# An FFN kernel with an adapter in front: five PSUM banks for y, two for transposes, and VectorE's work placed anew

## The chip, the cores and the metric

One Trainium2 chip, one core. Times are device microseconds of one execution; the kernel before has three timed runs and one profiled execution. In the views, PE is TensorE, PEld its weight loads, DVE VectorE, ACT ScalarE, POOL GpSimd, SP SyncE (it issues nearly all transfers), and PEq, SPq and the like are the sequencers of the engines.

## The reference, cut to what matters

Sixteen batches of 512 tokens with 512 features. The adapter takes one of eight profiles for each batch, then an FFN of 1536 hidden features with quantised weights and activations follows. The scale of each activation quantisation is taken from the largest magnitude in the whole tensor, so nothing of a step can be quantised before all sixteen batches are through the step before it.

```python
# adapter, profile_ids gives one profile for each batch
z = relu(einsum('bsh,bhk->bsk', x, Wd) + bd)          # 512 -> 128
y = x + einsum('bsk,bkh->bsh', z, Wu) + bu            # 128 -> 512
h = (y - mean(y)) * rsqrt(var(y) + 1e-5) * g + b
# FFN
h = act_qdq(h)                                        # scale = max|h| / 32767
up, gate = act_qdq(h @ dq(w_up).T), act_qdq(h @ dq(w_gate).T)
gate = act_qdq(gate * sigmoid_u16(gate))
out = x + act_qdq(gate * up) @ dq(w_down).T
```

`dq` rounds each block of 32 weights to 4 bits with a scale of its own.

## The kernel before

Five engines run five instruction streams, ordered by hand and tied by semaphores. All tiles lie at fixed places in SBUF (`hmem`, `wgs`) and in PSUM, which has eight banks of 128x512 f32.

**Adapter (`z_mm`, `y_mm`, `transposes` on TensorE).** Per batch: z of 128x512 from the transposed input (four f32 matmuls, eight records in the trace) into bank 0; relu on ScalarE (`relu`); y as four tiles of 128 tokens, each a bias matmul (L1673) and an f32 matmul (L1675), into banks 1, 2, 3 in turn; VectorE adds x to each tile and takes its statistics (`stats`, L1138 and L1142); GpSimd computes the reciprocal standard deviation (`rstd`, L681); VectorE derives the shift (`shifts`, L1166); ScalarE normalises the four tiles (`norm`, L743); TensorE transposes them, sixteen pieces into banks 4 to 7, one bank for each of four feature tiles (L1683); ScalarE evicts the four with gain and bias of the profile (`evac_h`, L751). `reduce_h` (L1170) takes the largest magnitude of a finished batch, 128x2048. TensorE's order is z of batch b+1, y of b, transposes of b-1; ScalarE's is relu b+1, upper halves of a gate unit, evictions of b-1, norm of b.

**Gate weights, beside the adapter.** Block maxima of 1 MB pieces (`block_maxima`, three of them), scales (`scales_first`, `scales_second`), their way through HBM (`spill_gate_scales`), and then six units of weights. A unit is loaded by nine transfers, eight of which spread rows of scales over 32 partitions each (`load_gate_unit`, after batch 3, 4, 5, 6, 7 and 9), quantised by VectorE (`unit_quant`, L1098 and L1100), summed by GpSimd (`gate_sums`, L651 to L656), and split into f16 upper halves by ScalarE (`gate_upper`, L724 and L725) and lower halves by VectorE (`gate_lower`, L1115 and L1116). From unit 2 on the load waits for the lower halves of an earlier unit (`unit_free`). VectorE quantises unit d in batch 4 + d (unit 5 in batch 10) and takes its lower halves one batch later. Its order in a batch was:

```python
for b in range(B - 1):
    stats(b)
    if b >= 2:
        reduce_h(b - 2)
    shifts(b)
    ...
    if b in split_at:
        gate_lower(split_at[b])
    if b in quant_at:
        unit_quant(quant_at[b])
```

**SyncE's queue.** After y of batch b it loads x transposed, down weights of b+3, up weights and bias of b+2, and, behind the transposes and evictions of b-1, x and the column of b+3; then a unit. The transposed x of batch 13 also waits for the quantisation of unit 5, since it lands where a unit buffer was.

**FFN.** Gate products by a Strassen-like scheme (L1768 to L1770, first `first_copy` at L799), up products (L1723 to L1725), then the down projection in pairs of batches (L1839 to L1841): seven products 4, 1, 7, 2, 6, 5, 3 of a pair, ScalarE's `carry_out` (L988) copying three of them into `carry`, and four quadrants of the output. In a quadrant x is first increased by a `carry` (`pad`, L710, on GpSimd), then the product is scaled and added (`result`, L1569, on VectorE), then stored. VectorE also quantises (`quant_o`, L1512), takes lower halves (`lower_o`, L1517) and combines (`combine_o`, L1560) for the next pair. Product 4 waits for the result of quadrant c22, whose bank it takes.

Of the kernel before, what the change touches and what calls it, by code (L numbers as in the profile page):

```python
# [6 lines left out]
ALU = mybir.AluOpType  # L7
# [40 lines left out]
def adaln_ffn(nc, x, xT, ids, wd_dn, wu_dn, upb, cols, wnat, wtr, wgu, out):  # L48
# [9 lines left out]
    with ExitStack() as ctx:  # L58
# [95 lines left out]
        def z_place(b):  # L154
            return ptr + 3 if b == 1 else pz
# [74 lines left out]
        pz, py, ptr = 0, [1, 2, 3], 4  # L230
# [56 lines left out]
        split_at = {b + 1: d for b, d in quant_at.items()}  # L287
        unit_load_at = {3: 0, 4: 1, 5: 2, 6: 3, 7: 4, 9: 5}
# [29 lines left out]
        pads = ("c11", "c21", "c22", "c12")  # L318

# [32 lines left out]
        def _(sp):  # L352
# [46 lines left out]
            def load_wd(b):  # L399
                p = profile(b)  # L400
                sp.dma_start(wdn[wd_place(b)], wd_dn[bass.ds(p, 1)].rearrange("a p (k n) -> p (a k) n", n=KB)).then_inc(in_z[wd_place(b)], 16)

            def load_col(b):
                p = profile(b)
                sp.dma_start(col[b % 4], cols[bass.ds(p, 1)].rearrange("a p n -> p (a n)")).then_inc(in_c[b % 4], 16)

            def load_y(b):
                p = profile(b)
                sp.dma_start(wup[b % 2], wu_dn[bass.ds(p, 1)].rearrange("a p n -> p (a n)")).then_inc(in_y[b % 2], 16)
                if b == 0:  # L410
# [47 lines left out]
            load_x_in(1)  # L458
            load_col(2)
            load_x_in(2)  # L460
            load_blocks(0, 0, [0, 1])


            for b in range(B):
                if b + 3 < B:
# [8 lines left out]
                    load_wd(b + 3)  # L474
# [3 lines left out]
                if b + 3 < B:  # L478
# [3 lines left out]
                    load_col(b + 3)  # L482
# [152 lines left out]
        def _(pool):  # L635
# [76 lines left out]
            for i in range(1, B // 2):  # L712
                pad(i, "c11")
                pad(i, "c21")
                pad(i, "c22")
# [1211 lines left out]
```

## Time and profile before

| | us |
|---|---|
| runs | 1636.64, 1639.46, 1639.56; median 1639.46 |
| profiled execution | 1642.21, its span 1640.4 |
| TensorE busy | 1589.3 (97%) |
| VectorE busy | 1364.4 (83%) |
| ScalarE busy | 973.2 (59%) |
| GpSimd busy | 208.2 (13%) |
| mean granted clock of TensorE | 0.982 of full speed |
| transfers | 372.96 MB, 227 GB/s over the span |
| first gate product | starts 226.28 |

A row of the timeline gives start and duration in us, engine, line, operation, what it writes and reads, and in brackets the idle time before it and what ended that. Busy shares over the whole span mix stages: the adapter (to 226 us) has other limits than the products. [...] A DMA share of 1 means that all 16 DMA engines are busy; values slightly above it are how full engines show.

### The profile page before, as it was taken

The numbers are of one execution on the slowest core, as the hardware profiler recorded it, in microseconds if no ns is written. First come the engines' busy times: TensorE is split into PE (matmuls) and PEld (weight loads), VectorE is DVE, ScalarE is ACT, GpSimd is POOL, SyncE is SP. The second block draws the span as 40 slices with busy tenths as digits, with TensorE's granted clock in tenths as the row PEclk, the third lists the DMA queues.
The fourth block names the chain that finished last, engine by engine and source line by source line (L and its number), as shares of the span: only waits on it lengthen the run. The fifth ranks groups of instructions, "written<-read, shape, count | busy, mean of one in ns | idle before, by whom it ended". The sixth has DMA issues, their size and how long they took to land.

```text
span 1640.4 us, 19248 instructions
## 1 busy us (share of the span) xinstructions
PE 1589.3 (97%) x7038; PEld 718.6 (44%) x7038; DVE 1364.4 (83%) x1503; ACT 973.2 (59%) x767; POOL 208.2 (13%) x162
## 2 busy tenths in 40 slices
PE   8878989999999999999999999999998999999999
PEld 3334444444444444444444444444443444444444
DVE  4888888898889987699888888888769989999972
ACT  2555666333333322598878778777587686767630
POOL 0022100000011000041221211100000221322121
PEclk8978999999999999999999999999999999999999
DMA  9698503552556665688877777777797666756611
GB/s 352 232 296 262 200 1 130 205 180 119 190 170 196 207 231 200 242 316 271 273 262 257 264 260 262 258 254 252 275 351 288 236 244 244 282 218 256 243 65 52
DMA packets 111437, 372.96 MB, mean 227 GB/s; under 512 B 12850, under 2 KB 19826, under 8 KB 91906
## 3 DMA queue, kind: packets, MB, share of 16 engines
q1 hardware_dynamic: 102642, 355.23, 62.7%
q10 hardware_dynamic: 8720, 16.78, 2.7%
q8 instruction: 42, 0.69, 0.2%
q14 instruction: 33, 0.27, 0.1%
HBM read 225.60 MB, written 146.37 MB: 227 GB/s over the span
## 4 chain that ended last, share of the span: by engine, by line
PE 80%; DVE 8%; DMA 5%; issue 3%; ACT 3%; POOL 1%; SPq 1%; DVEq 0%; ACTq 0%; POOLq 0%
PE psum L1723 10%; PE psum L1725 10%; PE psum L1724 10%; PE psum L1768 9%; PE psum L1769 9%; PE psum L1770 9%; PE psum L1839 6%; PE psum L1840 6%; PE psum L1841 6%; PE psum L1675 3%; PE psum L1660 2%; DVE wgs L1512 2%; DMA hmem<-s_scr 2%; DMA hmem<-up_scr 2%; POOL hmem L710 1%
## 5 line engine op out<-in xcount | busy, mean ns | idle before, releaser
L1723 PE MATMUL psum<-hmem 128*128 128x512 f16 x768 | 291.1, 379 | 0.0
L1725 PE MATMUL psum<-hmem 128*128 128x512 f16 x768 | 291.1, 379 | 0.0
L1724 PE MATMUL psum<-hmem 128*128 128x512 f16 x768 | 291.1, 379 | 0.0
L1768 PE MATMUL psum<-hmem,wgs 128*128 128x512 f16 x672 | 255.4, 380 | 3.5 <-ACT hmem L799 2.5
L1769 PE MATMUL psum<-hmem,wgs 128*128 128x512 f16 x672 | 255.4, 380 | 0.0
L1770 PE MATMUL psum<-hmem,wgs 128*128 128x512 f16 x672 | 255.3, 380 | 0.0
L1839 PE MATMUL psum<-hmem 128*128 128x512 f16 x532 | 203.1, 382 | 8.4 <-ACT hmem L988 4.4
L1840 PE MATMUL psum<-hmem 128*128 128x512 f16 x532 | 202.9, 381 | 0.0
L1841 PE MATMUL psum<-hmem 128*128 128x512 f16 x532 | 202.7, 381 | 0.0
L1223 DVE CUSTOM_DVE_ANT_0 hmem<-psum,hmem 128x512 f32<-128x512 f32 x192 | 127.6, 687 | 41.6 <-PE psum L1770 38.4
L1415 DVE TENSOR_REDUCE umax<-hmem 128x2048 f32 (+1 forms) x47 | 107.4, 2286 | 44.6 <-ACT wgs L898 39.8
L772 ACT ACTIVATE hmem<-psum 128x2048 f32<-128x2048 f32 x47 | 88.1, 1874 | 76.4 <-PE psum L1725 76.4
L939 ACT ACTIVATE wgs<-hmem,K 128x2048 int16<-128x2048 f32 x48 | 95.3, 1996 | 55.3 <-DMA hmem<-up_scr 29.9
L1245 DVE TENSOR_REDUCE gabs<-hmem 128x1 f32<-128x1024 f32 x96 | 112.6, 1214 | 3.3
L1723 PEld LDWEIGHTS psum<-hmem 128*128 128x128 f16 x768 | 75.2, 98 | 90.9 <-issue 0.5
L1725 PEld LDWEIGHTS psum<-hmem 128*128 128x128 f16 x768 | 75.2, 98 | 90.6
L1724 PEld LDWEIGHTS psum<-hmem 128*128 128x128 f16 x768 | 75.2, 98 | 90.5
L877 ACT ACTIVATE wgs<-hmem,K 128x2048 int16<-128x2048 f32 x48 | 95.5, 1990 | 13.4 <-DVE hmem L1406 7.1
L1768 PEld LDWEIGHTS psum<-hmem,wgs 128*128 128x128 f16 x672 | 65.9, 98 | 85.1 <-issue 4.1
L1770 PEld LDWEIGHTS psum<-hmem,wgs 128*128 128x128 f16 x672 | 65.9, 98 | 79.7 <-issue 0.8
L1769 PEld LDWEIGHTS psum<-hmem,wgs 128*128 128x128 f16 x672 | 65.8, 98 | 79.1 <-issue 0.7
L1560 DVE TENSOR_TENSOR hmem<-hmem 128x2048 f16<-128x2048 f16 x61 | 85.3, 1424 | 15.1 <-PE psum L1841 15.0
(217 smaller groups left out, 2602.7 us busy)
## 6 DMA issues: line engine op xcount, KB each, us to landing
gate_scr<-hmem SPq DMA_DIRECT2D x48, 1024.0 KB, 5.0
hmem<-gate_scr SPq DMA_DIRECT2D x48, 1024.0 KB, 7.3
hmem<-up_scr SPq DMA_DIRECT2D x48, 1024.0 KB, 6.9
up_scr<-hmem SPq DMA_DIRECT2D x47, 1024.0 KB, 4.7
hmem<-xT_in SPq DMA_DIRECT2D x16, 1024.0 KB, 6.7
hmem<-x_in SPq DMA_DIRECT2D x16, 1024.0 KB, 8.0
wgs<-g_scr SPq DMA_DIRECT2D x32, 512.0 KB, 7.5
hmem<-xT_in SPq DMA_DIRECT2D x32, 512.0 KB, 4.8
```

Source lines behind the costliest of these rows:

```text
L1223: V.tensor_tensor_reduce(view[:, at * S:(at + 1) * S], bank[:, g, :], view[:, copy_at * S:(copy_at + 1) * S], 1.0, 0.0, ALU.add, ALU.max, ...
L1245: V.tensor_reduce(gabs[:, col_:col_ + 1], g_raw[n % 2][:, g, u, :], AX.X, ALU.max, apply_absolute_value=True).then_inc(g_abs, 1)
L1415: V.tensor_reduce(umax[:, bass.ds(n, 1)], raw[h], AX.X, ALU.max, apply_absolute_value=True)
L1723: T.matmul(half[m % 2][:, o, :], hi, ah, start=(kt == 0), stop=False)
L1724: T.matmul(half[m % 2][:, o, :], hi, al, start=False, stop=False)
L1725: last = T.matmul(half[m % 2][:, o, :], lo, ah, start=False, stop=(kt == HK - 1))
L1768: T.matmul(bank[:, g, :], hi, mh, start=first, stop=False, skip_group_check=chained)
L1769: T.matmul(bank[:, g, :], hi, ml, start=False, stop=False, skip_group_check=chained)
L1770: last = T.matmul(bank[:, g, :], lo, mh, start=False, stop=(kt == 1), skip_group_check=chained)
L1839: T.matmul(bank[:, g, :], hi, mh, start=first, stop=False, skip_group_check=chained)
L1840: T.matmul(bank[:, g, :], hi, ml, start=False, stop=False, skip_group_check=chained)
L1841: last = T.matmul(bank[:, g, :], lo, mh, start=False, stop=end, skip_group_check=chained)
```

## The change

Five groups of edits.

1. PSUM: y has banks 1 to 5, transposes have banks 6 and 7 in turn (tile kt into bank 6 + kt % 2), z of batch 1 goes into bank 7. `y_mm` waits for adds five tiles back instead of three, `transposes` for the eviction two tiles back instead of four.
2. VectorE: `reduce_at` says after which batches' stats the reductions come: none in batches 5 to 8, two in batch 12, three in 13 and three in 14. `gate_lower`, or else the first reduction, stands between stats and shifts. The three block maxima come in batches 0, 1 and 2.
3. First loads: batch by batch, with up weights directly behind down weights and column. ScalarE writes the bias parts to HBM and reads the rows of batches 0 and 1. One profile value is read for several loads. TensorE computes y(0) ahead of z(1).
4. TensorE: 14 fillers ahead of the transposes of batch 15.
5. Down projection: the additions of `pad` move from GpSimd into `result` on VectorE, and ScalarE's `carry_out` waits for them in the order of the results.

```diff
@@ z_place and the banks
-            return ptr + 3 if b == 1 else pz
+            return ptr + 1 if b == 1 else pz
...
-        pz, py, ptr = 0, [1, 2, 3], 4
+        pz, py, ptr = 0, [1, 2, 3, 4, 5], 6
...
+        reduce_at = {3: (0,), 4: (1,), 9: (2,), 10: (3,), 11: (4,), 12: (5, 6), 13: (7, 8, 9), 14: (10, 11, 12)}
@@ SyncE, first loads
             load_xT(0)
             sp.wait_ge(ids_in, 16)
-            load_wd(0)
-            load_col(0)
-            load_xT(1)
-            load_wd(1)
-            load_col(1)
-            sp.wait_ge(bias_ok, 1)
-            sp.dma_start(b_scr, bias_part).then_inc(bias_out, 16)
-            load_x_in(0)
-            load_xT(2)
-            load_wd(2)
-            load_y(0)
-            load_y(1)
-            load_x_in(1)
-            load_col(2)
+            for b in range(3):
+                if b > 0:
+                    load_xT(b)
+                p = profile(b)
+                load_wd(b, p)
+                load_col(b, p)
+                if b < 2:
+                    load_wup(b, p)
+                    load_x_in(b)
+            load_blocks(0, 0, [0])
             load_x_in(2)
-            load_blocks(0, 0, [0, 1])
+            load_blocks(0, 0, [1])
 
 
             for b in range(B):
@@ GpSimd, down projection
-            def pad(i, kind):
-                q = 4 * i + kinds.index(kind)
-                pool.wait_ge(x_moved[q % XR], 32 * (q // XR) + 16)
-                pool.wait_ge(d_copy, 6 * (i - 1) + {"c11": 2, "c21": 4, "c22": 6, "c12": 6}[kind])
-                nc.gpsimd.tensor_tensor(xr[q % XR], xr[q % XR], carry[kind == "c21"], ALU.add).then_inc(d_add, 1)
...
@@ ScalarE
-                    nc.scalar.activation(hT[b][:, kt, :], psum[:, ptr + kt, :], ACT.Identity,
+                    nc.scalar.activation(hT[b][:, kt, :], psum[:, ptr + kt % 2, :], ACT.Identity,
...
+            act.wait_ge(bias_ok, 1)
+            act.dma_start(b_scr, bias_part).then_inc(bias_out, 16)
+            act.wait_ge(bias_out, 16)
+            for b in range(2):
+                act.dma_start(bup[b], b_scr[bass.ds(first_two[b], 1)].rearrange("a r n -> (a r) n")).then_inc(in_y[b], 16)
             relu(0)
...
                 if n == 0:
+                    wait(act, d_add, 4 * (i - 1) - 1)
+                if n == 1:
                     wait(act, d_add, 4 * (i - 1))
-                if n == 1:
-                    wait(act, d_add, 4 * (i - 1) - 2)
@@ VectorE
                 stats(b)
-                if b >= 2:
-                    reduce_h(b - 2)
+                if b in (1, 2):
+                    block_maxima(0, 0, b)
+                if b in split_at:
+                    gate_lower(split_at[b])
+                elif b in reduce_at:
+                    reduce_h(reduce_at[b][0])
                 shifts(b)
-                if b == 1:
+                if b == 0:
                     block_maxima(0, 0, 0)
                 if b == 2:
-                    block_maxima(0, 0, 1)
-                    block_maxima(0, 0, 2)
                     scales_first(0, 0, 1, 3)
                 if b == 3:
                     scales_second(0, 0, 1)
-                if b in split_at:
-                    gate_lower(split_at[b])
                 if b in quant_at:
                     unit_quant(quant_at[b])
+                for j in reduce_at.get(b, ())[b not in split_at:]:
+                    reduce_h(j)
...
+                dve.wait_ge(x_moved[q % XR], 32 * (q // XR) + 16)
+                dve.wait_ge(d_copy, 6 * (i - 1) + {"c11": 2, "c21": 4, "c22": 6, "c12": 6}[kind])
+                V.tensor_tensor(xr[q % XR], xr[q % XR], carry[kind == "c21"], ALU.add).then_inc(d_add, 1)
+                dve.wait_ge(d_add, done)
@@ TensorE
-                        wait(pe, y_added, 4 * b + t - 2)
+                        wait(pe, y_added, 4 * b + t - 4)
...
-                    wait(pe, h_evac, 4 * b + kt - 3)
+                    wait(pe, h_evac, 4 * b + kt - 1)
...
             z_mm(0)
-            z_mm(1)
             pe.wait_ge(const_ok, 3)
             y_mm(0)
+            z_mm(1)
...
+            pe.wait_ge(w_lo, 1)
+            for _ in range(14):
+                keep_busy(pz, wgs[:, 0, 0:P], wgs[:, 0, 0:S])
             pe.wait_ge(yn_half_ok, 1)
             transposes(B - 1)
```

VectorE from the last small operation of a batch's stats to the adds of the next, in batch 6, where lower halves (wgs from hmem or wgs, first waiting for `w_hi`) and a unit (waiting for `w_in`) meet. Before:

```order
L1160 SCALAR_TENSOR_TENSOR hmem<-hmem 128x4 [waits ag_done]
L1170 TENSOR_REDUCE hmax<-hmem 128x1 [waits h_evac]
L1166 SCALAR_TENSOR_TENSOR hmem<-hmem 128x4 [waits rstd_ok]
L1115 SCALAR_TENSOR_TENSOR wgs<-wgs 128x2x512 [waits w_hi]
L1116 TENSOR_TENSOR wgs<-wgs 128x2x384
L1098 TENSOR_TENSOR hmem<-hmem 128x1024 [waits w_in0]
L1100 TENSOR_TENSOR hmem<-hmem 128x2x512 [waits w_q]
L1138 TENSOR_TENSOR hmem<-psum,hmem 128x512 [waits y_done,in_x3]
```

and now:

```order
L1155 SCALAR_TENSOR_TENSOR hmem<-hmem 128x4 [waits ag_done]
L1110 SCALAR_TENSOR_TENSOR wgs<-wgs 128x2x512 [waits w_hi]
L1111 TENSOR_TENSOR wgs<-wgs 128x2x384
L1161 SCALAR_TENSOR_TENSOR hmem<-hmem 128x4 [waits rstd_ok]
L1093 TENSOR_TENSOR hmem<-hmem 128x1024 [waits w_in0]
L1095 TENSOR_TENSOR hmem<-hmem 128x2x512 [waits w_q]
L1133 TENSOR_TENSOR hmem<-psum,hmem 128x512 [waits y_done,in_x3]
```

The reduction has left the batch and the lower halves stand ahead of the shift.

VectorE at the end of batch 13's stats, up to the adds of batch 14. Before:

```order
L1160 SCALAR_TENSOR_TENSOR hmem<-hmem 128x4 [waits ag_done]
L1170 TENSOR_REDUCE hmax<-hmem 128x1 [waits h_evac]
L1166 SCALAR_TENSOR_TENSOR hmem<-hmem 128x4 [waits rstd_ok]
L1138 TENSOR_TENSOR hmem<-psum,hmem 128x512 [waits y_done,in_x2]
L1138 TENSOR_TENSOR hmem<-psum,hmem 128x512 [waits y_done]
```

and now:

```order
L1155 SCALAR_TENSOR_TENSOR hmem<-hmem 128x4 [waits ag_done]
L1165 TENSOR_REDUCE hmax<-hmem 128x1 [waits h_evac]
L1161 SCALAR_TENSOR_TENSOR hmem<-hmem 128x4 [waits rstd_ok]
L1165 TENSOR_REDUCE hmax<-hmem 128x1 [waits h_evac] x2
L1133 TENSOR_TENSOR hmem<-psum,hmem 128x512 [waits y_done,in_x2]
L1133 TENSOR_TENSOR hmem<-psum,hmem 128x512 [waits y_done]
```

Two more reductions stand before the adds; batch 14 reads alike.

## Rows read from the trace of the kernel before

**Rows 1.** Two stretches with unit loads: busy by engine, granted clock, DMA share, GB/s.
```profile
100.00:120.00 20.00, 16.24 (x48) 7.62 (x48) 14.67 (x24) 10.09 (x14) 5.07 (x7) 0.77 1.06 285
120.00:140.00 20.00, 17.34 (x53) 8.94 (x52) 16.91 (x29) 11.79 (x17) 4.86 (x6) 0.83 1.03 282
```

**Rows 2.** Waits, 0 to 226 us: who waited for whom, total, times, longest.
```profile
PE psum L1673 <- DVE hmem L1138: 21.3, 8, 4.5
```

**Rows 3.** VectorE in order of time: start, us, instruction, idle before it.
```profile
32.47 1.48 DVE L1138 TENSOR_TENSOR hmem<-psum,hmem 128x512 f32<-128x512 f32 x2 [1.33 <-PE psum L1675]
57.34 1.28 DVE L1138 TENSOR_TENSOR hmem<-psum,hmem 128x512 f32<-128x512 f32 x2
60.72 0.69 DVE L1138 TENSOR_TENSOR hmem<-psum,hmem 128x512 f32<-128x512 f32 x1 [1.50 <-PE psum L1675]
81.46 1.22 DVE L1098 TENSOR_TENSOR hmem<-hmem 128x1024 int16<-128x1024 f32 x1 [4.17 <-DMA hmem<-s_scr]
142.59 1.23 DVE L1098 TENSOR_TENSOR hmem<-hmem 128x1024 int16<-128x1024 f32 x1 [1.55 <-DMA hmem<-s_scr]
...
156.59 1.48 DVE L1138 TENSOR_TENSOR hmem<-psum,hmem 128x512 f32<-128x512 f32 x2 [0.70 <-PE psum L1675]
179.12 1.48 DVE L1138 TENSOR_TENSOR hmem<-psum,hmem 128x512 f32<-128x512 f32 x2 [1.70 <-PE psum L1675]
199.27 1.48 DVE L1138 TENSOR_TENSOR hmem<-psum,hmem 128x512 f32<-128x512 f32 x2 [1.74 <-PE psum L1675]
207.52 1.28 DVE L1138 TENSOR_TENSOR hmem<-psum,hmem 128x512 f32<-128x512 f32 x2
```

**Rows 4.** VectorE in order of time: the reduction of a batch.
```profile
151.54 2.28 DVE L1170 TENSOR_REDUCE hmax<-hmem 128x1 f32<-128x2048 f32 x1
```

**Rows 5.** TensorE in order of time, adapter and first gate product.
```profile
7.50 7.13 PE L1660 MATMUL psum<-hmem 128*128 128x512 f32 x16 [0.94 <-DMA hmem<-down_w]
17.79 1.00 PE L1673 MATMUL psum<-hmem,ones 3*128 3x512 bf16 x2 [3.16 <-issue]
18.72 3.78 PE L1675 MATMUL psum<-hmem 128*128 128x512 f32 x4
...
193.98 3.60 PE L1660 MATMUL psum<-hmem 128*128 128x512 f32 x8
197.51 0.60 PE L1673 MATMUL psum<-hmem,ones 3*128 3x512 bf16 x2
202.31 1.91 PE L1683 MATMUL psum<-ident,hmem 128*128 128x128 f32 x16
226.28 0.38 PE L1768 MATMUL psum<-hmem,wgs 128*128 128x512 f16 x1
```

**Rows 6.** ScalarE in order of time: table load, a unit's upper halves, evictions.
```profile
11.26 1.28 ACT L736 ACT_TABLE_LOAD   x1 [11.26 <-PE psum L1660]
86.96 1.06 ACT L724 ACTIVATE wgs<-hmem 128x1024 f16<-128x1024 f32 x1 [6.13 <-POOL hmem L656]
87.92 0.83 ACT L725 ACTIVATE wgs<-hmem 128x768 f16<-128x768 f32 x1
89.40 2.79 ACT L751 ACTIVATE hmem<-psum,hmem 128x512 f32<-128x512 f32 x4 [0.65 <-PE psum L1683]
```

**Rows 7.** Down projection, VectorE: order of time, and by shape with its mean.
```profile
1504.88 4.45 DVE L1512 SCALAR_TENSOR_TENSOR wgs<-wgs,K 128x2048 int16<-128x2048 int16 x1
1541.41 4.51 DVE L1560 TENSOR_TENSOR hmem<-hmem 128x2048 f16<-128x2048 f16 x2
L1512 DVE SCALAR_TENSOR_TENSOR wgs<-hmem,K,wgs 128x2048 int16<-128x2048 int16 x16 | 37.5, 2341 | 0.8 <-ACT wgs L939 0.8
```

**Rows 8.** Waits in the down projection, 1200 us to the end.
```profile
DVE hmem L1569 <- POOL hmem L710: 23.2, 7, 9.7
PE psum L1839 <- ACT hmem L988: 4.4, 5, 3.7
PE psum L1839 <- DVE hmem L1569: 1.0, 5, 0.3
```

More of the change, by code:

```diff
@@ L318, in adaln_ffn @@
         pads = ("c11", "c21", "c22", "c12")
+        results = ("c11", "c22", "c12", "c21")
         def out_count(i, kind):
@@ L473, in _ @@
                     load_xT(b + 3)
-                    load_wd(b + 3)
+                    p = profile(b + 3)
+                    load_wd(b + 3, p)
                 if b + 2 < B:
@@ L481, in _ @@
                     wait(sp, h_evac, 4 * b)
-                    load_col(b + 3)
+                    load_col(b + 3, p)
                 if b == 0:
@@ L704, in _ @@
             all_max(om_ok, 1, k("om"), k("oma"), oma_ok)
-            def pad(i, kind):
-                q = 4 * i + kinds.index(kind)
-                pool.wait_ge(x_moved[q % XR], 32 * (q // XR) + 16)
-                pool.wait_ge(d_copy, 6 * (i - 1) + {"c11": 2, "c21": 4, "c22": 6, "c12": 6}[kind])
-                nc.gpsimd.tensor_tensor(xr[q % XR], xr[q % XR], carry[kind == "c21"], ALU.add).then_inc(d_add, 1)
[L712 to L715, printed above, removed]
-                pad(i, "c12")
         @block.scalar
@@ L750, in evac_h @@
                     act.wait_ge(tr_done, 4 * b + kt + 1)
-                    nc.scalar.activation(hT[b][:, kt, :], psum[:, ptr + kt, :], ACT.Identity,
+                    nc.scalar.activation(hT[b][:, kt, :], psum[:, ptr + kt % 2, :], ACT.Identity,
                                          scale=c[:, kt:kt + 1], bias=c[:, 4 + kt:5 + kt]).then_inc(h_evac, 1)
+            act.wait_ge(ids_in, 16)
+            first_two = [act.value_load(ids_sb[0:1, b:b + 1], min_val=0, max_val=n_prof - 1) for b in range(2)]
+            act.wait_ge(bias_ok, 1)
[3 more added lines that the diff above has]
+                act.dma_start(bup[b], b_scr[bass.ds(first_two[b], 1)].rearrange("a r n -> (a r) n")).then_inc(in_y[b], 16)
             relu(0)
@@ L1137, in add @@
                     dve.wait_ge(y_done, 4 * b + t + 1)
-                    V.tensor_tensor(xin[r][:, t, :], psum[:, py[(4 * b + t) % 3], :], xin[r][:, t, :], ALU.add).then_inc(y_added, 1)
+                    V.tensor_tensor(xin[r][:, t, :], psum[:, py[(4 * b + t) % 5], :], xin[r][:, t, :], ALU.add).then_inc(y_added, 1)
                 def bn(t):
@@ L1565, in result @@
                 bank, k_ = {"c11": (z_bank, 2), "c22": (y_bank, 7), "c12": (w_bank, 3), "c21": (y_bank, 4)}[kind]
-                dve.wait_ge(d_add, 4 * (i - 1) + pads.index(kind) + 1)
+                done = 4 * (i - 1) + results.index(kind) + 1
+                dve.wait_ge(x_moved[q % XR], 32 * (q // XR) + 16)
+                dve.wait_ge(d_copy, 6 * (i - 1) + {"c11": 2, "c21": 4, "c22": 6, "c12": 6}[kind])
+                V.tensor_tensor(xr[q % XR], xr[q % XR], carry[kind == "c21"], ALU.add).then_inc(d_add, 1)
+                dve.wait_ge(d_add, done)
                 for g in parts:
@@ L1657, in z_mm @@
                 if b != 1:
-                    wait(pe, z_act, b)
+                    wait(pe, z_act, 1 if b == 2 else b)
                 for kt in range(HK):
@@ L1669, in y_mm @@
                 for first in range(0, ST, 2):
-                    two = [(t, py[(4 * b + t) % 3]) for t in (first, first + 1)]
+                    two = [(t, py[(4 * b + t) % 5]) for t in (first, first + 1)]
                     for t, bank in two:
-                        wait(pe, y_added, 4 * b + t - 2)
+                        wait(pe, y_added, 4 * b + t - 4)
                         T.matmul(psum[:, bank, :], ones[:, :], bup[r], start=True, stop=False)
@@ L1680, in transposes @@
                 for kt in range(HK):
-                    wait(pe, h_evac, 4 * b + kt - 3)
+                    wait(pe, h_evac, 4 * b + kt - 1)
                     for t in range(ST):
-                        last = T.transpose(psum[:, ptr + kt, t * P:(t + 1) * P],
+                        last = T.transpose(psum[:, ptr + kt % 2, t * P:(t + 1) * P],
                                            xin[b % 4][:, t, kt * P:(kt + 1) * P], ident[:, :])
@@ L1732, in ffn @@
                     pair_of_batches(i)
-            pe.wait_ge(w_lo, 1)
             for _ in range(24):
```

12 lines of the change are left out of this document (6 added, 6 removed).

## Prediction

> **What bounds the kernel now.** I read the stretches first, then the waits, then the timelines of VectorE and TensorE side by side. TensorE is busy for 97% of the span (the table above); what it loses it loses mostly in the adapter, which ends with the first gate product at 226.28 us [rows 5]. Three resources take turns there.
>
> Early and late in the adapter TensorE sets the pace: two batches from 179.12 to 199.27 us, 10.07 us for one [rows 3], made of z (193.98 to 197.51, 3.55), y (to 202.31, 4.8) and sixteen transposes (the rest, 1.7) [rows 5]. Between units 0 and 4 the DMA engines are full: share 1.06 and 1.03 at 285 and 282 GB/s [rows 1]. VectorE got unit 0 at 81.46 and unit 4 at 142.59 us, waiting for the transfer both times: 61.1 us for four batches, 15.3 each [rows 3]. The third is VectorE's order. [...]
>
> **The change part by part.**
>
> *Start.* x^T, down weights and up weights of batch 0 now come first, and ScalarE issues the bias rows. y(0) started at 17.79 after 3.16 us of idling [rows 5]. Sixteen z records took 7.13 us from 7.50 [rows 5], so z(0) alone ends near 11.1; the table load (1.28) and the relu (0.7, like an eviction over as many elements) take 2.0 us from 11.26 [rows 6], and y(0) can start at 13.4 if the bias rows are there. z(1) moves behind y(0), so y(1) follows y, z and z: at full clock 13.4 + 4.8 + 3.55 + 3.55 = 25.3, its first add 1.76 later (197.51 to 199.27 [rows 3, 5]), 27.1 us. But after the 3.16 us idle, four matmuls took 3.78 us [rows 5], twice what the full clock gives, and an idle of 2.3 us stands there now. With 5.1 us of the way slow at half speed it would be 32.2. I take 30.5, nearer that end because the idle is nearly as long, against 32.47 [rows 3]: **-2.0**.
>
> *Two banks for the transposes.* A tile of four transposes takes 0.44 us (a quarter of 1.7 [rows 5]), one eviction 0.70 (2.79 for four [rows 6]). Tile 2 must wait for eviction 0 and tile 3 for eviction 1, so the sixteen end 0.85 us later and a TensorE-bound batch takes **10.9** instead of 10.07 us. Batch 3 gets its first add at 30.5 + 2 x 10.9 = 52.3 (before 57.34 [rows 3]).
>
> *Unit 0.* From that add to unit 0 took 81.46 - 57.34 = 24.1 us [rows 3]. The steps between are the same; five y banks take out the 1.50 us wait for TensorE [rows 3], of which I leave 0.2. 52.3 + 22.8 = 75.1: **-6.3**.
>
> *Units 0 to 4.* The ring carries the same four batches and four units between these two landings, and waiting less cannot shorten a full ring. The share of 1.03 beside 1.06 [rows 1] leaves some 1.4%: 61.1 x 0.986 = 60.3. Unit 4 lands at 135.4 and is quantised, two operations of 1.2 us [rows 3], by 137.8; before by 145.0.
>
> *From unit 4 to batch 12 a new chain waits.* Of ScalarE's work, the upper halves of a unit stand ahead of the evictions. They began 3.1 us behind the quantisation (81.46 + 2.4 to 86.96, GpSimd's sums between) and took 1.8 [rows 3, 6]. With four banks TensorE had passed by then; with two it stands in the transposes until two evictions and a tile (some 2 us) have followed: 3.1 + 1.8 + 2 = 6.9 us. Then z and the first add, 3.55 + 1.76: 12.2 us at full clock, 18 with z, y and tiles all at half. TensorE pauses for some 4.6 us of each 15. About half of a slow spell of 5 to 7 us [rows 1] should fall on work and cost 1.8: 14.0, nearer the fast end. In the full-ring batches this hides beneath the 15 us. At batch 10 nothing hides it: 137.8 + 14.0 = 151.8 (before 156.59 [rows 3], **-4.8**). Batch 11: 162.7. Unit 5 makes one more such stop: quantised at 151.8 + 5.5 (stats) + 2.3 (a reduction) + 2.4 = 162.0, transposes of batch 10 done at 168.9, batch 12 at 174.2 (before 179.12, **-4.9**). Its x^T is released by that quantisation and lands at about the same moment.
>
> *The late reductions.* stats of a batch cost VectorE 5.5 us: 199.27 to 207.52 is 8.25 [rows 3], less 0.5 of waits (the pair of adds takes 1.48 against 1.28, and a wait of 0.3) and 2.27 for a reduction [rows 4] and the shift. Further reductions cost 2.2. Batch 12 has two, 9.9 us, beneath TensorE's 10.9: batch 13 at 185.1. Batches 13 and 14 have three, 5.5 + 6.6 + 0.1 = 12.2 each, above it: batch 15 starts at 209.5 against 207.52 [rows 3], **+2.0**. The reductions taken out of the full-ring stretch had lain beside the DMA and cost nothing; here they are the path. The stretch from that add to the first product, 18.76 us [rows 3, 5], stays: the two late reductions and the pieces of batch 15 behind it are the same, and the 14 fillers of TensorE fit before the last norm. **Adapter +2.0 us.**
>
> *The additions of the down projection.* 28 additions of 128x1024 f32 go from GpSimd to VectorE. There one costs about 1.2 us (the unit's operation over as many elements, 1.22 [rows 3]), four a pair of batches 4.8. What comes back: with GpSimd adding, an operation of mean 2.34 us took 4.45 and a pair of additions took 4.51, which at 1.2 each is 2.4 [rows 7]; together 4.2. VectorE also waited for GpSimd, 23.2 us in seven waits, the longest 9.7 [rows 8], so 2.25 in each of the others. It ends up with a little less to do. [...] Little is won, since TensorE waited there only 3.7 us once, 0.7 in four more times for ScalarE and 1.0 in five for VectorE [rows 8]. I take 1.0 of the long one and nearly all of the others: **-2.6**. The bounds are all of it, -5.4, and, if nothing came back, 4.8 less 2.25 us in six pairs, +15, which the stretched rows exclude for the most part; +2 is the end I keep.
>
> *Sum.* +2.0 - 2.6 = **-0.6 us**. The profiled execution took 1642.2 (span 1640.4) and would take 1641.6; the median of the runs is 1639.46, 2.8 lower, so **1638.9**. About 0.2%, 3.3 us, is what a measurement of this kernel can tell from no change.
>
> **The rivals.**
>
> *The gains carry (faster).* TensorE resumes at full clock: 3.4 us more at the start (27.1) and 1.8 at batch 10, so 1638.9 - 5.2 = 1633.7. For it: the idle at the start is 0.9 us shorter. Against: the clock of rows 1. If moreover the ring had slack, the lower halves that release a unit's buffer come a reduction earlier, and four units win 2.2 us each: 1625. The share of 1.06 [rows 1] speaks against that.
>
> *The transposes hold TensorE (slower).* If it resumes at half clock all the way, batch 10 comes at 137.8 + 18 = 155.8, 4 us later, and the stop of unit 5 costs 1.5 more: 1638.9 + 5.5 = 1644.4. It decides once a stop leaves more than 5 us of z and y slow. For it: 3.78 us for four after 3.16 us of idling [rows 5]. Against: half clock held for less than half of the time [rows 1].
>
> *The additions are late (slower).* A result now stands behind its addition on VectorE, and product 4 of TensorE behind that. Were it 1 us late in six pairs, the 2.6 would be lost too: 1638.9 + 2.6 + 6 = 1647.5. Against: 2.25 us of waiting went.
>
> *The new order of loads does nothing.* ScalarE's bias rows land late among the big transfers, y(0) starts at 15.4, 2 us later: 1640.9, no change still. [...]
>
> **How the numbers follow.** Forecast and the idle order of loads, within 3.3 us: 0.45. Gains carry: 0.36. The two slower ones: 0.19. The likeliest case alone spans 1636 to 1642. The others reach to 1625 and 1647.5; with a tenth cut at either side, 1630 to 1645.
>
> **What would show it.** Right: first add of batch 1 near 30.5, unit 0 at 75, unit 4 near 135, a DMA share still above 1 between; TensorE waiting in the transposes for ScalarE after each unit; three reductions a batch in 13 and 14 with TensorE idle beside them; first product at 226 to 230 us; TensorE's waits in the down projection at about 3 us. Wrong: unit 4 before 130, against the full ring; batch 15 before 205, against the late reductions; batch 1 before 28; or longer waits of TensorE in the down projection.

## The result and the profile after

The change is **slower**: a median of 1647.78 us over seven runs against 1636.95 over seven, ratio 1.0057 (95% interval 1.0045 to 1.0069). Run twice more it gave 1.0062 (1.0042 to 1.0083) and 1.0035 (1.0020 to 1.0050). The forecast was no change, 1638.9 with 1630 to 1645 as its range; the result lies outside of it.

One trace of the change hides a large part of this. The profiled execution took 1641.47 us, the fastest of its seven, where that of the kernel before had taken 1642.21, slower than any of its seven timed runs. The profiled execution of the third run (again2) took 1646.29, near the median, so I read the adapter from that one. The last landmark before the products is the first gate product. VectorE in the first execution, then in again2, by start, us and idle time before:

```profile
28.87 1.48 DVE L1133 TENSOR_TENSOR hmem<-psum,hmem 128x512 f32<-128x512 f32 x2 [2.08 <-PE psum L1676]
50.80 1.48 DVE L1133 TENSOR_TENSOR hmem<-psum,hmem 128x512 f32<-128x512 f32 x2 [0.54 <-PE psum L1676]
70.14 1.28 DVE L1133 TENSOR_TENSOR hmem<-psum,hmem 128x512 f32<-128x512 f32 x2
```

```profile
31.18 1.48 DVE L1133 TENSOR_TENSOR hmem<-psum,hmem 128x512 f32<-128x512 f32 x2 [2.08 <-PE psum L1676]
53.10 1.48 DVE L1133 TENSOR_TENSOR hmem<-psum,hmem 128x512 f32<-128x512 f32 x2 [0.54 <-PE psum L1676]
70.34 0.16 DVE L1161 SCALAR_TENSOR_TENSOR hmem<-hmem 128x4 f32<-128x4 f32 x1 [8.97 <-POOL hmem L681]
72.80 1.28 DVE L1133 TENSOR_TENSOR hmem<-psum,hmem 128x512 f32<-128x512 f32 x2
84.74 1.23 DVE L1093 TENSOR_TENSOR hmem<-hmem 128x1024 int16<-128x1024 f32 x1 [4.20 <-DMA hmem<-s_scr]
...
146.32 1.22 DVE L1093 TENSOR_TENSOR hmem<-hmem 128x1024 int16<-128x1024 f32 x1 [4.81 <-DMA hmem<-s_scr]
160.79 1.48 DVE L1133 TENSOR_TENSOR hmem<-psum,hmem 128x512 f32<-128x512 f32 x2 [2.19 <-PE psum L1676]
183.51 1.48 DVE L1133 TENSOR_TENSOR hmem<-psum,hmem 128x512 f32<-128x512 f32 x2 [1.29 <-PE psum L1676]
194.48 1.48 DVE L1133 TENSOR_TENSOR hmem<-psum,hmem 128x512 f32<-128x512 f32 x2 [0.43 <-PE psum L1676]
207.12 1.28 DVE L1133 TENSOR_TENSOR hmem<-psum,hmem 128x512 f32<-128x512 f32 x2
219.16 1.28 DVE L1133 TENSOR_TENSOR hmem<-psum,hmem 128x512 f32<-128x512 f32 x2
```

| landmark, us | before [rows 3, 5] | forecast | again2 | off by |
|---|---|---|---|---|
| first add of batch 3 | 57.34 | 52.3 | 53.10 | +0.8 |
| unit 0 quantised | 81.46 | 75.1 | 84.74 | +9.6 |
| unit 4 quantised | 142.59 | 135.4 | 146.32 | +10.9 |
| first add of batch 10 | 156.59 | 151.8 | 160.79 | +9.0 |
| first add of batch 12 | 179.12 | 174.2 | 183.51 | +9.3 |
| first add of batch 15 | 207.52 | 209.5 | 219.16 | +9.7 |
| first gate product | 226.28 | 228.3 | 237.48 | +9.2 |

Nearly the whole miss appears in one row: from batch 3 to unit 0 it took 31.6 us where 22.8 were forecast, 8.8 of the 9.2 us. The steps behind it add 1.3 us over the units, take 1.9 off between unit 4 and batch 10, and keep the rest to the end. The row to see is VectorE's shift, 8.97 us idle for GpSimd. GpSimd in again2 there, and TensorE and ScalarE behind it:

```profile
48.29 1.01 POOL L681 TENSOR_TENSOR hmem<-hmem 128x4 f32<-128x4 f32 x1 [9.95 <-DVE hmem L1155]
56.99 0.38 POOL L645 PARTITION_ALL_REDUCE K<-K  x1 [7.70 <-issue]
69.26 1.05 POOL L681 TENSOR_TENSOR hmem<-hmem 128x4 f32<-128x4 f32 x1 [11.89 <-issue]
78.35 1.01 POOL L681 TENSOR_TENSOR hmem<-hmem 128x4 f32<-128x4 f32 x1 [8.04 <-DVE hmem L1155]
```

```profile
73.52 3.96 PE L1684 MATMUL psum<-ident,hmem 128*128 128x128 f32 x16 [6.27 <-ACT hmem L731]
```

```profile
70.54 2.93 ACT L731 ACTIVATE hmem<-hmem 128x512 f32<-128x512 f32 x4 [10.80 <-DVE hmem L1161]
```

"issue" says that GpSimd waited for nothing that the profile shows: batch 3's variance (L1155) was there at 59.2, yet its reciprocal deviation started at 69.26. The wait then passes down the chain: shift, norm, transposes. The transposes that follow take 3.96 us instead of 1.91 [rows 5]: after 6.27 us of idling TensorE is at half of full speed (granted clock 0.50 from 73.5 to 77.5 us, 1.00 from 60 to 64). The path to unit 0 leaves by VectorE: in its order `scales_second` of batch 3 stands behind the shift, and the way of the scales through HBM and the loads of unit 0 stand behind `scales_second`. In the chain of work that ended last, of the first execution, the same stall is the longest step before the units:

```profile
55.69 1.22 issue
56.93 9.67 issue
67.76 1.36 DVE hmem L1076
```

What was foreseen stands in the rows too. The full rings (all 16 DMA engines busy) and the clock from unit 0 to unit 4, in the first execution (share 1.06 and 1.05, clock 0.93 and 0.81, beside [rows 1]):

```profile
100.00:120.00 20.00, 13.83 (x54) 7.26 (x53) 15.07 (x30) 11.43 (x16) 6.99 (x8) 0.93 1.06 300
120.00:140.00 20.00, 17.56 (x47) 8.07 (x45) 10.58 (x20) 12.33 (x17) 5.26 (x6) 0.81 1.05 307
```

TensorE's waits for evictions took the place of those for VectorE's adds, 21.3 us in eight waits with three banks for y [rows 2], here over 0 to 226 us (total, times, longest):

```profile
PE psum L1684 <- ACT hmem L739: 21.7, 15, 5.1
```

And y(0) waited for the bias rows that ScalarE had issued, and then ran at full clock (1.00 from 15.36 to 17.90 us):

```profile
15.36 0.59 PE L1674 MATMUL psum<-hmem,ones 3*128 3x512 bf16 x2 [2.25 <-DMA hmem<-b_scr]
15.88 1.98 PE L1676 MATMUL psum<-hmem 128*128 128x512 f32 x4
```

**The other stages.** From the first gate product to the first down product the kernel before took 951.8 us in its trace, the change 948.7, 947.8 and 948.4 in its three. A trace of the kernel before with one copy edited (before_no_allred, below) has 947.9: the trace of before lost some 3.8 us in a stage that no edit touches, which is why it flattered the change. From there to the end of the span it was 462.3, and 458.6 to 458.7 in the three of the change, so the down projection gained 3.7. Of this 1.1 us are fewer idle us of TensorE (12.5 instead of 13.7); the other 2.5 are busy time, 446.1 instead of 448.7 us for the same 2052 matmuls, at a mean granted clock of 1.00 instead of 0.99. TensorE's waits there, now and before:

```profile
PE psum L1842 <- DVE hmem L1557: 4.5, 2, 3.0
PE psum L1842 <- ACT hmem L983: 2.8, 1, 2.8
PE psum L1842 <- DVE hmem L1579: 1.9, 1, 1.9
```

```profile
PE psum L1839 <- ACT hmem L988: 4.4, 5, 3.7
PE psum L1839 <- DVE hmem L1560: 3.0, 1, 3.0
PE psum L1839 <- DVE hmem L1578: 1.9, 1, 1.9
PE psum L1839 <- DVE hmem L1569: 1.0, 5, 0.3
```

### The profile page after: what moved, and what is told of

It reads as the page before. It is cut to its first block, busy times and chain, and to the rows that moved or that the text cites. A ratio compares the mean times of both kernels' runs of the same rounds, so it can differ in the third digit from the quotient of the medians.

```text
span 1639.7 us, 19226 instructions
## 1 busy us (share of the span) xinstructions
PE 1583.6 (97%) x7052; PEld 716.0 (44%) x7052; DVE 1367.2 (83%) x1531; ACT 973.6 (59%) x767; POOL 129.9 (8%) x134
## 4 chain that ended last, share of the span: by engine, by line
PE 83%; DVE 5%; DMA 5%; ACT 3%; issue 2%; SPq 1%; POOL 1%; DVEq 0%; ACTq 0%; POOLq 0%
PE psum L1727 10%; PE psum L1729 10%; PE psum L1728 10%; PE psum L1771 9%; PE psum L1773 9%; PE psum L1772 9%; PE psum L1842 8%; PE psum L1844 8%; PE psum L1843 8%; DMA hmem<-up_scr 2%; DMA hmem<-s_scr 2%; PE psum L1661 1%; PE psum L1676 1%; DVE hmax L1165 1%; ACT wgs L934 1%
## 5 line engine op out<-in xcount | busy, mean ns | idle before, releaser
L1727 PEld LDWEIGHTS psum<-hmem 128*128 128x128 f16 x768 | 75.1, 98 | 91.0 <-issue 0.5
L1729 PEld LDWEIGHTS psum<-hmem 128*128 128x128 f16 x768 | 75.1, 98 | 90.7
L1728 PEld LDWEIGHTS psum<-hmem 128*128 128x128 f16 x768 | 75.1, 98 | 90.5
L875 ACT ACTIVATE wgs<-wgs,K 128x2048 f32<-128x2048 int16 x48 | 96.1, 2003 | 1.6
```

Of the source, the lines that this page charges most:

```text
L1727: T.matmul(half[m % 2][:, o, :], hi, ah, start=(kt == 0), stop=False)
L1728: T.matmul(half[m % 2][:, o, :], hi, al, start=False, stop=False)
L1729: last = T.matmul(half[m % 2][:, o, :], lo, ah, start=False, stop=(kt == HK - 1))
```

## The experiments

Ratios are to the kernel before, timed beside it on the same chip; they are not exactly the quotients of the medians.

### Is it GpSimd, and do the parts add up?

**again.** The change unedited. Two explanations stood against each other. If the stall of GpSimd is the cost, it had to come back, some 10 us behind the all-reduce, with a ratio of 1.0045 to 1.007. The other is theory B of the expectations, the banks and TensorE's clock.

> The changed kernel once more, for a second trace. Its timed executions had a median of 1647.8 us, its profiled one took 1641.5. [...] Theory B (the transposes' two banks hold TensorE, which resumes at half clock, by chance more or less often): the GpSimd gap is the same as before (10.98 us) and the execution's length goes with the granted clock between 66 and 160 us.

Measured 1646.35 us, 1.0062 (1.0042 to 1.0083). The stall is there once more, 7.84 us ahead of the all-reduce and 11.33 behind it, in an execution of 1641.93.

**again2.** The change unedited, a third time.

> The changed kernel a third time, for a third trace. Both traces so far were of short executions (1641.5 and 1641.9 us), where the stretch from the quantisation of unit 4 to batch 10 took 14.5 us at full clock; the kernels without the stall had 17.2 there, at 0.53 to 0.79. If this trace is of a longer execution (1646 or more), I expect the same late unit 0 (82 to 84 us) and in addition such a slow stretch, or a later start, and batch 15 at 217 or later.

Measured 1644.37, 1.0035 (1.0020 to 1.0050); the trace is the one above, of 1646.29 us. Unit 0 was late and batch 15 at 219.16, as expected, but the slow stretch was not where I had expected it: from unit 4 to batch 10 it took 14.5 us as in the other two; the units themselves took 61.6 us for four instead of 59.2. The step from batch 3 to unit 0, with the stall in it, hardly differs between the three traces (31.2, 31.0 and 31.6 us). What differs is the start (batch 3 at 50.8, 52.5 and 53.1) and the stretch of the units, and two of the three traces are of short executions.

**down_only.** The kernel before with edit 5 alone.

```diff
-            for i in range(1, B // 2):
-                pad(i, "c11")
...
+                V.tensor_tensor(xr[q % XR], xr[q % XR], carry[kind == "c21"], ALU.add).then_inc(d_add, 1)
```

> The kernel before with one edit, the additions of the down projection on VectorE. By my prediction -2.6 us, ratio 0.9984 (0.997 to 0.9995); by the rival that the additions are late +6 us, ratio 1.0037. From the profiled pair (TensorE busy 299.99 us of 300 between 1300 and 1600 against 298.3) I expect the first, TensorE idle in the down projection by no more than 3 us.

Measured 1634.52, 0.9989 (0.9978 to 1.0001). The median agrees with my term and the rival of late additions falls; the interval alone, which reaches 1.0001, does not tell the gain from zero. The stage behind the first down product took 456.1 us in its trace, against 462.3 before.

**adapter_only.** The change with the additions back on GpSimd, so edits 1 to 4.

> The changed kernel with the additions of the down projection back on GpSimd, so edits 1 to 4 alone. If the parts add up, it is 2.7 us slower than the changed kernel, ratio to the kernel before 1.007 to 1.009. A side question: in every kernel without those additions GpSimd's first affine_select waited 9 us behind a MODIFY_POOL_CONFIG, in the kernel before 0.5. [...]

Measured 1650.41, 1.0088 (1.0066 to 1.0111), and 237.34 us at the first gate product. Edits 1 to 4 cost 12 us in the medians, 14 by the ratio (four runs), and edit 5 gives some 4 back by the length of its stage (462.8 and 458.6 us). The side question has its answer in the last section.

**no_allred.** The maximum over the partitions of smax0 is left out; a copy on GpSimd stands in its place.

```diff
-                    all_max(smax_ok, 1, k("smax0"), k("sall0"), sall_ok)
+                    pool.wait_ge(smax_ok, 1)
+                    nc.gpsimd.tensor_copy(k("sall0"), k("smax0")).then_inc(sall_ok, 1)
```

> The changed kernel, but GpSimd copies smax0 to sall0 where it took the maximum over the partitions with an all-reduce: the maximum over the partitions of the gate weights' scales is left out. [...] Theory B (banks and clock): unit 0 comes early, but the stops in the transposes eat it; ratio stays at 1.004 or more.

Measured 1638.68, 1.0004 (0.9991 to 1.0018): 7.7 us below the change timed beside it (again). With the stall as the cost I had expected 6 us or more less and 0.997 to 1.002, by theory B 1.004 or more. The step from batch 3 to unit 0 took 23.0 us (56.34 to 79.37), where I had forecast 22.8. Unit 0 itself came 4 us later than the 75 that I had expected, since batch 1 had started late here, at 34.4.

**old_banks.** The change with three banks for y and four for the transposes.

> The changed kernel with the PSUM banks as before (three for y, four for transposes), all else changed. If two banks for the transposes are the cost (0.85 us in each TensorE-bound batch, some ten of them, and the stops of TensorE for ScalarE of up to 5 us after each unit), it is 6 to 10 us faster than the changed kernel, ratio to the kernel before 0.998 to 1.002. If the GpSimd stall is the cost, it changes by less than 4 us: 1.003 to 1.007, and the stall stands in its trace.

Measured 1642.63, 1.0051 (1.0032 to 1.0069), with the stall in its trace (10.64 us). The stall stays; the median is 3.7 us below that of again, but the intervals of the two overlap: the banks are not the main cost.

### The same maximum without the all-reduce

**fix_pe.** TensorE transposes smax0 into a row of a free y bank, VectorE takes the maximum and its power of two, a matmul with ones brings it back to 128 partitions. Nothing is left out.

```diff
+                    T.transpose(psum[0:1, 2, 0:P], k("smax0"), ident[:, :]).then_inc(top_ok, 1)
                 transposes(b - 1)
+                    T.matmul(psum[:, 2, P:P + 1], ones[0:1, :], k("mxb").bitcast(BF16)[0:1, 0:1],
+                             start=True, stop=True).then_inc(top_ok, 1)
```

> The changed kernel, but the maximum of smax0 over the partitions is taken on TensorE and VectorE: a transpose into a row of PSUM, a maximum over the row, its power of two to bf16, and a matmul with ones back to 128 partitions. [...] Theory B (the stall was harmless, the other kernel won by leaving out something else, its scales being other numbers): ratio 1.004 or more.

Measured 1638.89, 1.0000 (0.9987 to 1.0014), within the 0.999 to 1.003 that I had expected if the stall is the cost. GpSimd waits for VectorE alone there:

```profile
62.88 1.01 POOL L681 TENSOR_TENSOR hmem<-hmem 128x4 f32<-128x4 f32 x1 [10.49 <-DVE hmem L1164]
```

So the stall is worth some 6 to 10 us of the change (1.0035 to 1.0062 against 1.0000; 7.7 us side by side in no_allred), and what is left of the adapter's edits eats the gain of the down projection.

### Why it cost nothing before

**before_no_allred.** The kernel before with the copy of no_allred; the same maximum is left out. The question is whether the 6.86 us between the all-reduce and the reciprocal deviation cost anything there: 0.9985 to 1.0015 if not, 3 us or more less if they did.

> The kernel before, with the all-reduce of smax0 replaced by a copy on GpSimd; the maximum over the partitions is left out. [...]

Measured 1637.18, 0.9993 (0.9979 to 1.0008). No cost before the change that can be told from zero.

**hold_loads.** The change; SyncE holds x transposed and down weights of batch 6, up weights of batch 5 and what follows until batch 3's reciprocal deviation is there. If the idle time behind the all-reduce does not depend on the rings, it stays at 11 us and the ratio at 1.005 or more.

```diff
+                    if b == 3:
+                        sp.wait_ge(rstd_ok, 4)
```

> The changed kernel, in which SyncE holds the loads of batches 5 and 6 that follow y of batch 3 until GpSimd has computed batch 3's reciprocal deviation; everything else, the all-reduce too, stays. Full rings: from the all-reduce to the reciprocal deviation it takes 7 us or less instead of 11 to 12, unit 0 comes 3 to 5 us earlier, ratio to the kernel before 1.001 to 1.004. [...]

Measured 1647.17, 1.0046 (1.0028 to 1.0065). The windows of again2 and of this run, both ending in DMA share and GB/s, and GpSimd in this run:

```profile
58.00:60.00 2.00, 1.99 (x10) 1.09 (x9) 1.93 (x7) 1.66 (x3) 0.00 (x0) 1.00 0.90 328
60.00:62.00 2.00, 2.00 (x6) 0.76 (x4) 1.37 (x1) 0.00 (x0) 0.00 (x0) 1.00 1.04 374
62.00:64.00 2.00, 2.00 (x6) 0.79 (x6) 0.00 (x0) 0.00 (x0) 0.00 (x0) 1.00 1.04 403
```

```profile
58.00:60.00 2.00, 1.56 (x12) 1.08 (x11) 1.97 (x5) 1.80 (x3) 0.38 (x1) 1.00 0.00 0
60.00:62.00 2.00, 2.00 (x8) 1.04 (x7) 1.97 (x6) 1.09 (x2) 0.00 (x0) 1.00 0.00 0
62.00:64.00 2.00, 2.00 (x6) 0.51 (x5) 0.71 (x1) 0.00 (x0) 0.00 (x0) 1.00 0.00 0
```

```profile
58.47 0.38 POOL L647 PARTITION_ALL_REDUCE K<-K  x1 [7.83 <-issue]
65.72 1.05 POOL L683 TENSOR_TENSOR hmem<-hmem 128x4 f32<-128x4 f32 x1 [6.88 <-issue]
```

With idle rings GpSimd needs 6.88 us after the all-reduce, beside full ones 11.89. So the idle time went with what the DMA engines carried; my expectation of the time was wrong, since the spill of the scales and unit 0 stand behind the held loads in SyncE's queue, and unit 0 was quantised at 86.87, later than in the change.

In the kernel before GpSimd idled on both sides of the all-reduce too, and both times are put down to VectorE. GpSimd there, and the DMA engines beside it:

```profile
57.56 0.38 POOL L645 PARTITION_ALL_REDUCE K<-K  x1 [7.86 <-DVE K L1076]
64.80 1.05 POOL L681 TENSOR_TENSOR hmem<-hmem 128x4 f32<-128x4 f32 x1 [6.86 <-DVE hmem L1160]
```

```profile
58.00:60.00 2.00, 1.92 (x3) 0.94 (x4) 1.22 (x3) 0.00 (x0) 0.00 (x0) 0.52 0.00 0
60.00:62.00 2.00, 2.00 (x5) 0.71 (x4) 1.28 (x2) 0.00 (x0) 0.00 (x0) 0.62 0.00 0
62.00:64.00 2.00, 2.00 (x18) 1.79 (x16) 1.93 (x5) 1.51 (x3) 0.00 (x0) 1.00 0.41 56
```

The all-reduce starts 7.6 to 8.3 us behind the end of batch 2's reciprocal deviation in every trace that has it, in this kernel too, although the maximum that it reads was there at 50.3 us in the change (first execution) and only at 57.4 before. So having its input sooner did not make it start sooner. What changed is what comes behind it. Before, two block maxima (4.47 us) and a reduction (2.28 us) stood ahead of batch 3's adds on VectorE; batch 3 followed batch 2 by 14.8 us, its variance came at 64.55, and SyncE issued the loads of batch 6 at 62.0. The 6.86 us behind the all-reduce ran while the rings were mostly idle, and were over as the variance came. In the change (again2) batch 3 followed by 10.96 us, the loads of batch 6 were issued from 56.3, and the variance was there at 59.2, 2 us behind the all-reduce. Which edit did this is argued, not shown. It is not the banks, for old_banks has the stall, and not edit 5, which is not in the adapter. Edit 2 took a block maximum and the reduction out of batch 2. In even_allred (below) only the block maximum is out, and the stall is there (11.52 us), so the reduction is not needed for it. No run moves the block maximum without the new first loads of edit 3.

### The late reductions

**fixpe_oldred.** fix_pe with VectorE's order of before (edit 2 undone, save for the places of the block maxima).

> The kernel of the first run of this call (maximum on TensorE), with VectorE's order as in the kernel before: a reduction in each batch from 2 to 14, ahead of the shift, lower halves behind it. My prediction's term: the late reductions cost 12.2 against 10.9 us in batches 13 and 14, so batch 13 to batch 15 takes 21.9 us instead of 24.6 and the time falls by 2 to 3 us, while the reductions lie beneath the DMA between units 0 and 4 at no cost. Rival: the lower halves behind reduction and shift free the unit buffers and the shift later, each of the units comes up to 2 us later, and unit 4 comes at 144 or later; then it is 2 to 5 us slower.

Measured 1632.79, 0.9966 (0.9952 to 0.9979): 6.1 us below fix_pe, twice what I had expected. Batch 13 to 15 took 19.2 us, not 21.9: the last batch has no z ahead of its y, and took 8.25.

**even_lower_first** and **even_again.** fix_pe with one reduction a batch, but the lower halves ahead of the shift.

> The kernel with the maximum on TensorE, VectorE's reductions one to a batch (as before the change), but the lower halves ahead of the shift as in the change, and in those five batches the reduction behind the unit. It splits edit 2: with the old order altogether the ratio to the kernel before was 0.9966, with the new one 1.0000. If the late reductions cost it (batches 13 and 14 with three each: 12.6 and 12.0 us where 10.96 and 8.25 would do, 5.5 us in sum), this one stays at 0.996 to 0.998 and its batch 15 starts near 204.5; if the lower halves ahead of the shift cost it (reciprocal deviation 1.93 us beside them instead of 1.02, and a later norm), it is back at 0.999 to 1.001.

> The kernel with five banks for y and two for transposes, maximum on TensorE, even reductions, lower halves first, once more: 0.995 within its interval (0.9938 to 0.9962).

Measured 1630.80, 0.9950 (0.9938 to 0.9962), and 1630.48, 0.9950 (0.9933 to 0.9967). The late reductions are the second cost, 8 us in the medians. VectorE in batches 13 to 15 of fix_pe (three reductions each, no wait for TensorE ahead of the adds of 14 and 15), then of even_again:

```profile
188.98 1.48 DVE L1134 TENSOR_TENSOR hmem<-psum,hmem 128x512 f32<-128x512 f32 x2 [0.43 <-PE psum L1687]
194.97 2.28 DVE L1174 TENSOR_REDUCE hmax<-hmem 128x1 f32<-128x2048 f32 x1
197.24 4.47 DVE L1174 TENSOR_REDUCE hmax<-hmem 128x1 f32<-128x2048 f32 x2
201.62 1.28 DVE L1134 TENSOR_TENSOR hmem<-psum,hmem 128x512 f32<-128x512 f32 x2
...
213.66 1.28 DVE L1134 TENSOR_TENSOR hmem<-psum,hmem 128x512 f32<-128x512 f32 x2
```

```profile
187.41 1.48 DVE L1134 TENSOR_TENSOR hmem<-psum,hmem 128x512 f32<-128x512 f32 x2 [2.62 <-PE psum L1688]
...
198.37 1.48 DVE L1134 TENSOR_TENSOR hmem<-psum,hmem 128x512 f32<-128x512 f32 x2 [2.62 <-PE psum L1688]
...
206.62 1.28 DVE L1134 TENSOR_TENSOR hmem<-psum,hmem 128x512 f32<-128x512 f32 x2
```

24.7 us against 19.2: 5.5 of the 8 stand in these rows; what the rest is stays open. Whether lower halves first is better than the old order (0.9950 and 0.9966) the intervals leave open.

**even_allred.** The change with the order of even_lower_first, its all-reduce kept.

> The changed kernel with even reductions and the lower halves ahead of the shift, but the all-reduce of smax0 on GpSimd. The same with the maximum on TensorE ran at 0.995. If stall and late reductions add up, this one has only the stall: 1.000 to 1.002. The block maxima of pieces 1 and 2 both lie a batch earlier than in the kernel before, as in the change, so its all-reduce comes as early. If the two share their gain, 0.997 to 0.999.

Measured 1640.81, 1.0014 (1.0002 to 1.0027). With even_lower_first it gives the stall 0.64%, with the change the late reductions 0.2 to 0.5%. These are two separate costs; added in full (0.50% from fix_pe) they would make 1.0064, and the change measured 1.0035 to 1.0062.

### Banks, loads, fillers

**noall_oldbanks.** no_allred with the old banks; the same maximum is left out.

> The changed kernel without the all-reduce of smax0 (GpSimd copies it, the maximum over partitions is left out) and with the PSUM banks as before. Against the kernel without the all-reduce and with the new banks (1638.7 us, ratio 1.0004): if the two banks for the transposes cost 0.85 us in each of some ten TensorE-bound batches and the stops for ScalarE behind units 4 and 5, this one is 4 to 9 us faster, 0.995 to 0.998; if five banks for y win back as much, it is the same within 2 us.

Measured 1638.19, 1.0004 (0.9992 to 1.0015), the same as with the new banks.

**even_y4t3** and **y4t3_early_copy.** even_lower_first with four and three banks; in the second VectorE fetches the maximum earlier.

> The best kernel so far (0.995: maximum on TensorE, even reductions, lower halves ahead of the shift) with four banks for y and three for transposes. Tile 3 of the transposes waits for an eviction that is done, so a TensorE-bound batch takes 10.1 to 10.3 us instead of 10.96: over batches 1 to 3 and 10 to 14 that is 5 us, and TensorE gets further into z and y behind units 4 and 5. By my prediction's term 3 to 6 us faster, 0.9915 to 0.993. By what the swap to the old banks did (no change, 1.0004 both), between 0.994 and 0.996, since TensorE then waits for VectorE's adds.

> Four banks for y, three for transposes, as in the run before, but VectorE copies the maximum out of z's bank between its last two statistics instead of behind the reduction, so z of batch 5 may start near 57.7 instead of 60.5 us. If the split of the banks was a real cost of the change (0.67 us a batch, some 5 us), 0.991 to 0.993 against the kernel before; if the gains at the banks are eaten by the stops behind the units, 0.994 to 0.996.

Measured 1630.92, 0.9954 (0.9938 to 0.9969), and 1629.05, 0.9949 (0.9931 to 0.9967). TensorE-bound batches took 10.29 us instead of 10.96, and the time did not fall by what this adds up to. The split of the banks is worth nothing that these runs resolve.

**oldred_oldloads** and **oldred_nofill.** fixpe_oldred with edit 3, or edit 4, undone.

> The kernel with the maximum on TensorE and VectorE's old order (0.9966), with the first loads, their queues and TensorE's first steps as before the change. My prediction gave the new start 2 us at batch 1, hidden behind nothing until unit 0. In the traces batch 1 of the changed starts came at 28.9 to 34.4 us, of the old starts at 30.2 and 32.5, which is no clear gain: I expect 0 to 2 us slower, 0.9965 to 0.998.

> The kernel with the maximum on TensorE and VectorE's old order (0.9966), without the 14 fillers of TensorE ahead of the last transposes. My prediction put them at nothing. If they keep the clock up for the last transposes it is 0.5 to 2 us slower without them; if they delay the transposes, faster. I expect the same within 1 us, 0.996 to 0.9975.

Measured 1632.72, 0.9970 (0.9958 to 0.9983), and 1632.38, 0.9963 (0.9950 to 0.9976). Both edits do nothing that can be told from zero.

## Why the prediction was wrong

**The step that failed is "Unit 0".** "The steps between are the same" gave 22.8 us from batch 3 to unit 0; the traces of the change have 31.0 to 31.6, the kernels without the stall 23.0 (no_allred) and 23.5 (fix_pe). My text speaks of GpSimd in the adapter only for the sums of a unit; the 6.86 us of idling behind the all-reduce, put down to VectorE, stood for free time. They need not have been: in hold_loads an idle time of the same length, 6.88 us, is put down to "issue", and batch 3's variance was there at 60.5, 5 us before it ended. When batch 3's statistics and the loads of batch 6 moved up to the all-reduce, it grew to 10.6 to 11.9 us and came onto the path. The rows give 6.9 us with idle rings, 7.6 to 8.3 ahead of the all-reduce, and 10.6 to 11.9 behind it beside full ones. In again2 the configuration records MODIFY_POOL_CONFIG stand at 49.5 and 57.3 us, right behind the instruction before each of the two idle times. What GpSimd does in them was not shown; the runs show that they come with the all-reduce and go with the DMA traffic.

**The sum.** Adapter +2.0 forecast, +11.2 in again2. Of the 9.2 that are missing 8.8 are this step; batch 3 was 0.8 late, and the misses behind it (+1.3, -1.9, +0.3 and smaller) nearly cancel.

**The start** (-2.0). Batch 1 came at 28.9, 30.5 and 31.2 in the traces of the change, as forecast. But the same loads gave up to 34.7 (even_again), the old loads gave 30.4 (oldred_oldloads), and undoing the edit changed 0.0004 of the ratio. y(0) waited for the bias rows up to 4.7 us (even_again). The rival "the new order of loads does nothing" came true beside the forecast's own path.

**Two banks** (10.9 us a batch). A TensorE-bound batch took 10.96, with TensorE waiting 0.43 us for an eviction in each. The size held, by some luck: with 0.44 us a tile and 0.70 an eviction the wait for two evictions adds 0.5 us, where the prediction has 0.85 and the traces 0.9. Its counterpart, the saved waits for VectorE [rows 2], I had left out of this step, and the runs show no net cost.

**Units 0 to 4** (60.3). 59.2, 59.1 and 61.6: DMA-bound as argued (share 1.06 and 1.05 in the first). **Unit 4 to batch 10** (16.4 from the start of the quantisation). 14.5 in all three traces of the change, at full clock; 17.2 in fix_pe, where the granted clock was 0.50 from 147 to 151 us, behind the stop. The 16.4 lie between the two, and a resumption at half clock, the rival, holds for some executions. The slow spell of 5 to 7 us in each 15 behind my 14.0 follows from the mean clocks of [rows 1], 0.77 and 0.83, with levels of 0.50 and 1.00: in the kernel before the clock was 0.50 from 100 to 102 us and 1.00 from 103 to 112.

**Late reductions** (12.2 a batch). 12.6 and 12.0. The term was right and was also the second real loss: I had netted it with gains of 4 to 5 us at batch 12 that the stall had eaten before they got there.

**Additions** (-2.6). The trace gives -3.7, the medians -2.7. The size held, the mechanism only in part. The stretched operations shrank as foreseen: `quant_o` and `combine_o` took up to 4.46 and 3.38 us in the kernel before, with GpSimd adding beside them, and at most 2.35 and 1.23 in the change. The waits for ScalarE and for `result` fell from 5.4 to 2.8 us, the 2.6 of the forecast; but the waits for VectorE's `combine_o` (L1560, now L1557) rose by 1.5, for VectorE did not end up with less to do (380.2 us busy in this stage instead of 375.7). That the sum is -3.7 comes from TensorE's 2.5 us less of busy time, which the forecast did not have and which no run explains.

Of the rivals for slower, neither priced what happened; both looked for it at engines that show their waits.

## What to carry to other kernels

Here GpSimd stood idle for 7.6 to 8.3 us ahead of the all-reduce of smax0 and for 6.9 to 11.9 us behind it. The traces of the change put this down to "issue", that of the kernel before to VectorE, which came last there. Look for such idle times on either side and count them as used before moving anything near them. Keep such an operation out of a stretch where GpSimd has a small part in each round of a pipeline, or take the maximum through TensorE and VectorE; here that, with one reduction a batch, gave 0.9950 where the change gave 1.0057. Work that was hidden beneath full DMA engines is not free elsewhere: three reductions in one batch made it 12.6 and 12.0 us long, where one took 10.96 and 8.25 (fix_pe and even_again). And one trace of either kernel can be off by 4 to 6 us: compare stage lengths over several before reading a difference of that size.

## What the runs showed of the hardware

GpSimd's first affine_select starts at 1.56 us in the kernel before, in before_no_allred and in adapter_only, which end with ordinary additions on GpSimd, and at 9.6 to 10.9 us in every kernel whose last GpSimd operation is an all-reduce, in down_only with the old loads too. Both kinds have a configuration record (MODIFY_POOL_CONFIG) ahead of it, at 1.5 us in the kernel before and at 1.3 in again2. adapter_only has the new first loads and starts it early, down_only has the old ones and starts it late, so the loads are not the reason. It goes with the last operation of the kernel; why, no run shows. In adapter_only and in down_only:

```profile
1.56 0.29 POOL L640 TENSOR_SCALAR_AFFINE_SELECT ident<-ident 128x128 f32<-128x128 f32 x1 [0.49 <-POOL ones L638]
```

```profile
10.26 0.28 POOL L641 TENSOR_SCALAR_AFFINE_SELECT ident<-ident 128x128 f32<-128x128 f32 x1 [9.20 <-issue]
```

The reciprocal deviation, 128x4 elements on GpSimd, takes 1.93 us instead of 1.02 in the batches where VectorE takes lower halves beside it, in every kernel with the lower halves ahead of the shift (six of sixteen in again2, 1.94 at most; 1.06 at most in the kernel before).
